# 16-head attention: the subtraction of the row maximum as a product over 64 rows, and the low halves of queries and keys taken later on VectorE

### What does this kernel compute?

```python
Q = (x @ Wq.T + bq).reshape(B, N, H, HD)      # H, HD = 16, 64
K = (x @ Wk.T + bk).reshape(B, N, H, HD)
V = (x @ Wv.T + bv).reshape(B, N, H, HD)
scores = jnp.einsum('bnhd,bmhd->bhnm', Q, K)
scores = scores * (SCALE * adaptive_scale)[None, :, None, None] / TEMP
w = jax.nn.softmax(scores, axis=-1)
attn = jnp.einsum('bhnm,bmhd->bnhd', w, V).reshape(B, N, H * HD)
y = x + (attn @ Wo.T + bo)
```

### What was edited?

The product that adds minus the maximum took one row for each head (row 0 and row 64 of `a_one` and `a_row`); it now takes 64 rows for each head, of which only the first holds something: `a_row` is cleared once ahead of the stage, and the rows behind the first come out of the transposition as zeros. On VectorE the low half of a group's queries is taken two steps behind its projection rather than one, that of its keys three steps behind rather than one, and within a step both stand behind the normalisation rather than ahead of it.

```diff
@@ scores (PE)
                 for o, (lo, hi) in enumerate(HALVES):
-                    nc.tensor.matmul(P[:, ST[(2 * m + o) % 3], :], a_one[lo:lo + 1, :], a_row[lo:lo + 1, g % 2, :],
+                    nc.tensor.matmul(P[:, ST[(2 * m + o) % 3], :], a_one[lo:hi, :], a_row[lo:hi, g % 2, :],
                                      start=False, stop=True).then_inc(a_st_ready, 1)
@@ heads_pool
             nc.gpsimd.memset(a_nm[:, :, :, :], 0.0)
+            nc.gpsimd.memset(a_row[:, :, :], 0.0)
             nc.gpsimd.memset(a_one, 1.0).then_inc(a_setup, 1)
@@ heads_dve
             for s in range(FIRST_STEP, LAST_STEP + 1):
                 if 0 <= s + 6 < T * GP:
                     maxima(s + 6)
-                if q_step(s - 1) is not None:
-                    low("q", q_step(s - 1))
-                if k_step(s - 1) is not None:
-                    low("k", k_step(s - 1))
                 if den_step(s - 1) is not None:
                     normalise(den_step(s - 1))
+                if q_step(s - 2) is not None:
+                    low("q", q_step(s - 2))
+                if k_step(s - 3) is not None:
+                    low("k", k_step(s - 3))
                 if out_step(s) is not None:
                     residual(out_step(s))
```

### What did one profiled run look like?

One profiled execution on the slowest core, in us unless ns is written; L12 is line 12 of the kernel. 1 busy time (PEld: TensorE's weight loads), 2 busy tenths in 40 slices (PEclk: granted clock), 3 DMA queues, 4 the chain that ended last, 5 costly groups with the idle time before them and its releaser, 6 DMA issues.

```text
span 1754.1 us, 26513 instructions
## 1 busy us (share of the span) xinstructions
PE 1326.5 (76%) x8624; PEld 655.8 (37%) x8624; DVE 1048.1 (60%) x1920; ACT 884.9 (50%) x1609; POOL 894.6 (51%) x734
## 2 busy tenths in 40 slices
PE   4666640996999999999852976770989999964396
PEld 1211120883223223232232864340875222213386
DVE  5899973674765766667172756453545676636153
ACT  6666630554665665656351543530764355543283
POOL 4777836561675766657424656016571122324474
PEclk8899865998999999999875987885999698986699
DMA  9999911229999900000022220001221011110223
GB/s 250 143 84 157 2 48 53 74 62 185 108 107 136 3 1 1 1 1 1 0 112 59 75 84 7 0 5 55 74 67 41 7 37 31 36 38 23 60 81 100
DMA packets 237533, 105.65 MB, mean 60 GB/s; under 512 B 107618, under 2 KB 229090, under 8 KB 236388
## 3 DMA queue, kind: packets, MB, share of 16 engines
q1 hardware_dynamic: 227428, 83.45, 36.4%
q0 software_dynamic: 9984, 20.60, 3.5%
HBM read 35.79 MB, written 68.21 MB: 59 GB/s over the span
## 4 chain that ended last, share of the span: by engine, by line
PE 60%; DVE 12%; POOL 11%; issue 9%; ACT 4%; DMA 3%; SPq 1%; POOLq 0%; ACTq 0%; DVEq 0%
PE P L480 13%; PE P L1255 7%; POOL s_slots L1047 5%; PE P L1239 5%; POOL WK L365 4%; PE P L1780 3%; PE P L896 3%; PE P L1214 2%; PE P L1242 2%; DVE WK L1910 2%; PE P L917 2%; PE P L895 2%; PE P L897 2%; PE P L1740 2%; PE P L1270 2%
## 5 line engine op out<-in xcount | busy, mean ns | idle before, releaser
L1053 POOL DMA_INDIRECT s_outs<-WK x184 | 215.4, 1170 | 148.1 <-ACT WK L969 112.0
L1390 POOL TENSOR_TENSOR WK<-WK 128x1024 f32<-128x1024 f32 x96 | 234.9, 2447 | 49.5 <-ACT WK L1340 49.1
L1430 DVE TENSOR_REDUCE y<-P 128x2 f16<-128x1024 f32 x128 | 157.3, 1229 | 121.9 <-PE P L1214 121.9
L1047 POOL DMA_INDIRECT s_slots<-WK x128 | 125.4, 980 | 113.2 <-DVE WK L788 76.6
L480 PE MATMUL P<-WK,w_hl 128*128 128x256 f16 (+1 forms) x1380 | 175.2, 282 | 3.2 <-issue 1.6
L1340 ACT ACTIVATE WK<-P 128x512 f32<-128x512 f32 x256 | 139.0, 595 | 61.3 <-PE P L1242 60.8
L365 POOL TENSOR_TENSOR WK<-WK 128x512 f32<-128x512 f32 x64 | 129.7, 2029 | 53.1 <-DVE WK L407 53.1
L852 PE MATMUL P<-ident_h,WK 128*128 128x128 f16 x368 | 38.2, 230 | 142.7 <-DMA WK<-s_slots 141.2
L480 PEld LDWEIGHTS P<-WK,w_hl 128*128 (+1 forms) x1380 | 133.9, 106 | 30.3 <-issue 12.1
L1910 DVE CUSTOM_DVE_ANT_0 WK<-P,WK 128x128 bf16<-128x128 f32 (+3 forms) x256 | 112.1, 488 | 52.9 <-PE P L1741 52.1
L1889 POOL TENSOR_SCALAR_AFFINE_SELECT WK<-WK 128x256 f32<-128x256 f32 x128 | 52.1, 408 | 178.0 <-ACT WK L1836 175.7
(11 more groups left out here) (265 smaller groups left out, 2894.2 us busy)
## 6 DMA issues: line engine op xcount, KB each, us to landing
s_slots<-blank SPq DMA_DIRECT2D x4, 10270.0 KB, 82.8
WK<-s_slots SPq DMA_DIRECT2D x92, 130.0 KB, 2.3
WK<-s_outs SPq DMA_DIRECT2D x32, 256.0 KB, 4.8
c_bounce<-raw SPq DMA_DIRECT2D x16, 256.0 KB, 2.0
s_outs<-WK POOLq DMA_INDIRECT x184
s_slots<-WK POOLq DMA_INDIRECT x128, 2.3
raw<-in_f_up SPq DMA_DIRECT2D x1, 2048.0 KB, 8.3
raw<-in_f_down SPq DMA_DIRECT2D x1, 2048.0 KB, 11.9
```

Of the source, the lines that this page charges most:

```text
L1047: nc.gpsimd.indirect_dma_start(s_slots[q], bass.IndirectOffsetOnAxis(ap=s_pos[:, t, i:i + 1], axis=0), rows_u[:, t, i, :], None).then_inc( ...
L1053: nc.gpsimd.indirect_dma_start(s_outs, bass.IndirectOffsetOnAxis(ap=blk_u[:, slot, t, TOK_SLOT:TOK_SLOT + 1], axis=0), s_o[:, ring, t, :], ...
L1390: nc.gpsimd.tensor_tensor(a_sum[:, g % 2, :, :], first, a_pt[:, m % PBUF, :, :], ALU.add)\
L1430: nc.vector.tensor_reduce(out=a_nm[:, g % 2, t, 0:65:64], in_=P[:, 0:2, :], op=ALU.max, axis=AX.X, negate=True).then_inc(a_max_done, 1)
```

### How long did it take before?

| what | value |
|---|---|
| time, median of 3 runs | 1758.97 us (1755.56 to 1763.11) |
| the profiled execution: its own time, and its span in the trace | 1755.85 us, 1754.1 us |
| TensorE matmul busy over the span | 1326.5 us (76%) |
| VectorE / ScalarE / GpSimd busy over the span | 1048.1 (60%) / 884.9 (50%) / 894.6 us (51%) |
| first and last start of the maximum's product (L1242) | 443.2 and 855.4 us |
| share of the chain that ended last: L1255, L1239, L1242 | 7%, 5%, 2% |

### What was expected?

The prediction took TensorE to bound the kernel in its stage. One shape change fewer per step (6 to 13 us, likely 11) and later low halves (0 to 2 us) gave 1748 us, 0.6% less, range 1740 to 1756.

### Faster or slower?

The kernel now needs 1.0% less time.

The changed kernel took 1739.22 us (median of 6 runs, 1735.76 to 1745.71); the kernel before took 1759.76 us in 6 runs (1745.62 to 1763.11). The ratio over the single runs, which is not the quotient of the two medians (0.988), is 0.9899, 95% interval 0.9859 to 0.9939: 11 to 25 us less. A run over 1.5% above the fastest of its kernel counts as slow and stays out of the ratios; in this document that is one run of the first experiment, at 1776.24 us.

What follows compares the result with a forecast made beforehand.

Steps and rivals of the forecast that it cites:

- TensorE bounds the stage: In the stage, TensorE's matmuls are busy for all 50 us of the window; VectorE, ScalarE and GpSimd work 65%.
- the three score pairs held it too long (0.74 us): L1239's six products should hold TensorE for 0.64 to 0.69 us, yet L1242 starts 0.74 us behind them.
- the change to 128 rows behind the product stays: Behind L1242: only the change of weights' shape ahead of it goes; the one to 128 rows stays.
- this term: TensorE, L1242: one change of weights' shape fewer, 0.05 to 0.1 us each; over 128 steps 6 to 13 us, likely 11.
- the price of VectorE's new order: VectorE's later low halves: worth little, 0 to 2 us, as TensorE waited for the maxima 1.6 us in 390 us.
- The feared way to the other side: Key's low half holds `a_f32`, TensorE waits about 0.5 us in 32 groups: 1770 us; slower by over 0.5%: 0.04.

Runs made afterwards that it cites:

- the first experiment: Against the kernel before: product over 64 rows and clearing of `a_row` alone, VectorE in the old order; 1753.48 us beside 1755.67 us, ratio 0.9995.

### Why was the prediction right, and which step of it failed?

The main cause of the gain is one change of shape fewer on TensorE in each step: the product that subtracts the maximum now loads its weights over 64 rows like the score products ahead of it. That took 0.09 us from the time ahead of the product and 0.01 us behind it, 128 times: the stage went from 412.2 to 399.0 us. A product over 32 rows, with the rest of the change kept, gave 412.2 us again; one change of shape more, in the kernel before, gave 425.7 us. TensorE was busy all the time in that stage before and after, so the 13.2 us went straight into the kernel's time. That it stayed busy after is owed to the other half of the change, VectorE's later low halves, as the third point tells.

- That TensorE bounds the stage, that the three score pairs held it too long (0.74 us) because of the change of shape behind them, and that the change to 128 rows behind the product stays: all as predicted. The size was a little low: 0.05 to 0.1 us for each change of shape, 6 to 13 us in all, likely 11, were given to this term, and it measured 13.2. The rows of the kernel before held it: the maximum's pair took 0.32 us where a pair with its own shape behind it took 0.23, which is a direct reading of 0.09 us, and the whole step gave 0.10.
- The predicted 1748 us lie 9 us above the measured median of 1739.2, which is just under the predicted range of 1740 to 1756; the forecast started from 1759 us, and that times the measured ratio is 1741. The stage accounts for 13.2 us of the gain, 2 us more than predicted; the interval of the measured gain, 11 to 25 us, holds that figure. What lies beyond 13 us isn't shown to be the change's: in the two profiled executions the rest of the kernel, apart from one later stage that follows the granted clock, took 1144.0 and 1143.4 us, and the kernel before itself took 1755.67 us (19 runs) and 1751.99 us (12 runs) beside the experiments, 4 to 8 us less than the 1759.76 us of the result.
- The step that failed is the price of VectorE's new order: "little", 0 to 2 us, because TensorE waited for the maxima for only 1.6 us. Alone it is indeed worth nothing (412.2 us). But the two halves don't add. With the product alone the stage took 418.4 us and the kernel was no faster (ratio 0.9995), so beside the product the new order is worth 19.4 us. The 1.6 us of waits held for the old spacing of the step only. There, in 20 of 32 groups, the keys' subtraction got past GpSimd's add by 0.09 us; steps 0.1 us shorter let the add go first, the subtraction takes 2.80 us rather than 0.68, the second long one in a row, and TensorE waits about 0.9 us for the maxima in each of these groups. What the gain depended on was not seen; that the total came near is luck in this, since the change brought both halves together.
- That this is the cause is shown from two sides. With the product and the later keys only, the queries' subtraction left at 2.83 us, the stage took 398.9 us; moving the queries as well, as the change does, gave nothing more. With the product, the old order and GpSimd's adds cut from 2.35 to 0.25 us, the stage took 398.9 us too.
- The feared way to the other side, the key's low half three steps behind still holding its float32 buffer, didn't come: TensorE was busy for all 399.0 us of the stage, ScalarE's emptying of the projections waited for TensorE only, and the later keys are what the gain needs. Its price was also added up wrongly: 0.5 us in each of 32 groups is 16 us, which on 1759 us makes 1775 and not 1770. The real danger was the opposite: a low half taken too early.

### What carries over to other kernels?

On TensorE, count the changes of weight shape in the inner step; padding a small product with zero rows to its neighbour's shape costs nothing in columns and here gave 0.1 us a change. A wait that is near zero in the profile is no proof of slack when two engines miss each other by 0.1 us: before shortening a step, look in the timeline at which off-path instructions just escape one another, and move them apart first. Test the halves of a change one by one and together: here one half alone cost 6.2 us in its stage, the other alone gave nothing, and both gave 13.2.

### What did the runs show of the hardware that was not expected?

- Which of the two engines starts first decides who pays, within 0.2 us: VectorE's subtraction of 0.68 us takes 2.80 when it starts 0.11 us behind GpSimd's add, and the add of 2.35 us takes 2.79 when it starts 0.09 us behind the subtraction. The same 20 of 32 groups went from the one to the other when the product alone was changed.
- The later causal attention, the same in all eight kernels, took 184.6 us with the product alone, 197.9 us in the kernel before, 201.6 us with the whole change and 203.7 us with 32 rows, from its first row maximum to its last value product, with mean granted clocks of 0.93, 0.83, 0.80 and 0.79. Here is its window in the run with the product alone, the granted clock third from the end:

```profile
1375.50:1560.10 184.60, 169.65 (x1243) 53.08 (x1243) 127.74 (x535) 102.86 (x149) 55.63 (x131) 0.93 0.13 33
```

The spread of 19 us is as large as the gain itself, so a difference of one per cent is better read from the stage than from the total. Why the clock was granted so differently there stays open.
